# Circular convolution on raw images with the norm's scale applied afterwards, and a reordered opening

### What is the reference?

```python
# first half: global circular convolution down the columns (kernel 56x1), one filter per channel
g   = group_norm(x, 32 groups) + meta_pe          # meta_pe: one value per channel and row
out = depthwise_conv(concat(g, g[:, :, :-1]), weight) + bias
x   = x + out
# second half, per token (pixel) over 96 channels
xs  = group_norm(x) as tokens;  xn = layernorm(xs) * ln_g + ln_b
mid = silu(xn @ fc1_w + fc1_b) @ fc2_w + fc2_b
q, k, v = xs @ qkv_w, per head, q and k normalised
o   = normalise(0.5 * v + (q @ (k.T @ v)) / pi) + mid     # k.T @ v in the kernel: running sum over tokens
x   = x + o @ proj_w + proj_b
```

### What does the change do?

The convolution is linear, so the scale and shift of the first norm are no longer applied ahead of it. Images are copied as they came into the piece buffers (by DVE, ACT or POOL, as a table says) and sent forward without waiting for statistics; `back` multiplies the result by the scale. Shift, position and bias become one value per channel and row (`offsets`): for images 0 and 1 POOL adds it to the image, for images 2 and 3 it is two more filter rows against ones in the piece. POOL makes the convolution of the position out of 7 products. The filter comes in four blocks, after images 0 and 1; the weights of the second half are loaded behind it. The opening holds only the first pair's convolution, then `back` of image 0 with the copies and `fwd` of image 2, then the first of image 3. Rest of image 3, `back` of image 1 and the whole second convolution go to gaps of the slots (six gaps a slot now instead of four; place 13 is slot 2, place 32 is slot 5). The `keep` steps ahead of conv parts are gone, others are fewer.

```diff
-KEEP = dict(mean=4, var=3, fwd=1, conv=3, back=4)
+KEEP = dict(mean=3, var=3, fwd=1, back=2)
+COPIER = {0: "APAPDDD", 1: "DPDPDPD", 2: "APAPAPA", 3: "PPPPPPA"}
 def opening():
...
+    steps = products[:4] + stats("in", 0)
+    steps += ahead(quads("copy", 0), quads("fwd", 0), 2) + products[4:]
+    second = ahead(quads("copy", 1), quads("fwd", 1), 2)
+    steps += [aggr] + second[:6] + [mean] + second[6:10] + [var] + second[10:] + [("pos",), scale, ("add", 0)]
+    parts = conv_parts(FIRST_GROUP)
+    steps += parts[:2] + stats("in", 1)[:4] + parts[2:3] + stats("in", 1)[4:] + parts[3:4]
...
+    steps += [("setup", 0)] + parts[9:10] + [("setup", 1)] + parts[10:11] + [("setup", 2)] + parts[11:] + [("setup", 3)]
+    third = ahead(quads("copy", 2), quads("fwd", 2), 2)
+    for q in range(QUADS):
+        steps += kept([("back", 0, q)]) + [("stats", "mid", 0, q - 1)] * (q > 0) + third[2 * q:2 * q + 2]
+    fourth = ahead(quads("copy", 3)[:4], quads("fwd", 3)[:3], 2)
...
-FILL_GAPS = (1, 4, 7, 9)
+FILL_GAPS = (1, 3, 4, 7, 9, 11)
 PARTS = [
-    (conv_parts(1)[FILLING:], 0, 2),
-    (quads(["back"], 1), 1, 2),
...
+    (stats("in", 3), [0, 0, 1, 1, 2, 3, 3]),
+    (quads("copy", 3)[4:], [0, 2, 3]),
+    (quads("fwd", 3)[3:], [0, 2, 4, 5]),
+    (gn_steps("in", 2), [0, 1, 3, 5]),
+    (gn_steps("in", 3), [6, 7, 9, 10]),
+    (quads("back", 1), [6, 8, 10, 11, 12, 15, 17]),
+    (stats("mid", 1), [7, 9, 11, 12, 13, 16, 18]),
+    (conv_parts(SECOND_GROUP), [13, 14, 16, 18, 19, 20, 22, 24, 26, 28, 30, 32]),
+    (quads("back", 2), [34, 36, 38, 40, 42, 44, 46]),
+    (quads("back", 3), [58, 64, 70, 76, 82, 86, 90]),
...
         def _(sp):
+            sp.dma_start(filt[:], filter_d).then_inc(s_vecs, 16)
             (image 0, constants)
+            sp.dma_start(x1[:, 1, :], x_d[1]).then_inc(s_load[1], 16)
+            for b in range(CIRC_BLOCKS):
+                (two copies of the filter block)
             (weights of the second half; image 2; image 3; offsets rows into the filter)
...
         def conv(g, p):
-                if not is_early(("conv", g, p)):
-                    keep_clock(dst, KEEP_LATE)
-                pe.matmul(dst[0:C, 0:1], ident[0:C, 0:C], ident[0:C, 0:1], start=True, stop=True)
-                        mm = pe.matmul(dst[r:r + S, N * k:N * k + N], circ[r:r + S, c, :], xt[r:r + S, c, w:w + N],
+                        mm = pe.matmul(dst[r:r + S, N * k:N * k + N], circ[r:r + rows, c, :], xt[r:r + rows, c, w:w + N],
...
         def conv_add(i, q):
-                                         scalar=vecs[:, 4:5], in1=quad_rows(i, q), op0=ALU.add, op1=ALU.add).then_inc(s_back_out, 1)
+                                         scalar=gn_a["in"][:, i, :], in1=quad_rows(i, q), op0=ALU.mult, op1=ALU.add).then_inc(s_back_out, 1)
...
-            def add_position(i, q):
+            def add_offsets(i):
+                for t in range(QUADS):
+                    nc.gpsimd.tensor_tensor(part, part, spread(offsets[:, i, n * t:n * (t + 1)], S), ALU.add).then_inc(s_added, 1)
```

More of the change, by code:

```diff
@@ L117 @@
 CONV_PARTS = C // CONV_CH
-XG_RING, SCALE_AHEAD = 4, 2
+XG_RING = 3
+FIRST_GROUP, SECOND_GROUP = 0, 1
 SECOND = 64
+FILTER_ROWS = (S, S + 2)
 CTOK = SECOND + S
+XTOK = SECOND + S + 2
 COLUMNS = (0, SECOND)
+CIRC_BLOCKS = 4
+BLOCK_CH = C // CIRC_BLOCKS
+R_TAPS, R_POS = 0, 2 * S
+R_COLS = R_POS + S
+PRODUCTS = 7
 LAG_QKV, LAG_FC2, LAG_KEY, LAG_A, LAG_FOLD, LAG_QA = 1, 2, 2, 2, 3, 9
@@ L168 @@
 PIECES = [(0, 2), (2, 4), (4, 6), (6, 7)]
-GN_STEPS = ["aggr", "mean", "var", "shift"]
+GN_STEPS = {"in": ["aggr", "mean", "var", "scale"], "mid": ["aggr", "mean", "var", "shift"]}
 def gn_steps(norm, image):
-    return [(step, norm, image) for step in GN_STEPS]
+    return [(step, norm, image) for step in GN_STEPS[norm]]
 def stats(norm, image):
     return [("stats", norm, image, t) for t in range(QUADS)]
-def quads(kinds, image):
-    return [(kind, image, q) for q in range(QUADS) for kind in kinds]
@@ L185, in columns, with quads @@
[L185 to L199, removed]
+def quads(kind, image):
+    return [(kind, image, q) for q in range(QUADS)]
@@ L202, in conv_parts @@
+COPIER = {0: "APAPDDD", 1: "DPDPDPD", 2: "APAPAPA", 3: "PPPPPPA"}
 def conv_parts(group):
     return [("conv", group, p) for p in range(CONV_PARTS)]
[L206 to L214, removed]
-KEEP = dict(mean=4, var=3, fwd=1, conv=3, back=4)
+PADDED_FIRST = ("w_qkv_hi", "w_qkv_lo", "w_1_hi", "w_1_lo", "xn_hi", "xn_lo")
@@ L239 @@
[L239 to L262, removed]
@@ L267, with ahead @@
-FILL_GAPS = (1, 4, 7, 9)
-PARTS = [
-    (conv_parts(1)[FILLING:], 0, 2),
-    (quads(["back"], 1), 1, 2),
[L271 to L281, removed]
+def ahead(copies, fwds, lead):
+    steps = []
+    for q in range(len(copies) + lead):
+        steps += copies[q:q + 1] + (fwds[q - lead:q - lead + 1] if q >= lead else [])
+    return steps
@@ new lines, in opening @@
+def opening():
+    products = [("product", j) for j in range(PRODUCTS)]
+    steps = products[:4] + stats("in", 0)
+    steps += ahead(quads("copy", 0), quads("fwd", 0), 2) + products[4:]
+    aggr, mean, var, scale = gn_steps("in", 0)
+    second = ahead(quads("copy", 1), quads("fwd", 1), 2)
+    steps += [aggr] + second[:6] + [mean] + second[6:10] + [var] + second[10:] + [("pos",), scale, ("add", 0)]
+    parts = conv_parts(FIRST_GROUP)
+    steps += parts[:2] + stats("in", 1)[:4] + parts[2:3] + stats("in", 1)[4:] + parts[3:4]
+    aggr, mean, var, scale = gn_steps("in", 1)
+    steps += [aggr] + parts[4:5] + [mean] + parts[5:6] + [var] + parts[6:7] + [scale, ("add", 1), ("pad", PADDED_FIRST)] + parts[7:9]
+    steps += [("setup", 0)] + parts[9:10] + [("setup", 1)] + parts[10:11] + [("setup", 2)] + parts[11:] + [("setup", 3)]
[3 more added lines that the diff above has]
+    fourth = ahead(quads("copy", 3)[:4], quads("fwd", 3)[:3], 2)
+    aggr, mean, var, shift = gn_steps("mid", 0)
+    last = stats("in", 2)
+    steps += [("stats", "mid", 0, QUADS - 1), ("setup", 4), aggr] + third[2 * QUADS:] + last[:1] + kept([mean]) + fourth[:4] + last[1:3]
+    return steps + kept([var]) + fourth[4:] + [shift, ("keep", KEEP_LAST)] + last[3:]
@@ L282 @@
+PLACED = sorted(((place, step) for steps, places in PARTS for place, step in zip(places, steps, strict=True)), key=lambda x: x[0])
 OPENING = opening()
@@ L388, in build @@
         gn_a = {k: sb(f"gn_a_{k}", [C, B, 1]) for k in NORMS}
-        gn_b = {k: sb(f"gn_b_{k}", [C, B, 1]) for k in NORMS}
+        gn_b = sb("gn_b", [C, B, 1])
+        gn_level, gn_std = sb("gn_level", [C, B, 1]), sb("gn_std", [C, B, 1])
         p_tok, p_ch, p_qkv0, p_qkv1, p_hid, p_root, p_conv, p_out = [
@@ L399, in root_parts @@
             return [home[0:TOK, 3 * KH * i + used.start:3 * KH * i + used.stop] for i in range(3)]
-        s_ident, s_vecs, s_const, s_circ = sem("s_ident"), sem("s_vecs"), sem("s_const"), [sem("s_circ0"), sem("s_circ1")]
+        s_ident, s_vecs, s_const, s_circ = sem("s_ident"), sem("s_vecs"), sem("s_const"), [sem(f"s_circ{b}") for b in range(CIRC_BLOCKS)]
         s_setup_pe, s_setup_dve, s_setup_act, s_setup_pool = [sem(f"s_setup_{e}") for e in ("pe", "dve", "act", "pool")]
-        s_memset, s_pad = sem("s_memset"), sem("s_pad")
+        s_memset, s_pad, s_pad_xn = sem("s_memset"), sem("s_pad"), sem("s_pad_xn")
         s_load0 = [sem(f"s_load0_{p}") for p in range(len(PIECES))]
@@ L406, in build @@
         s_store = sem("s_store")
-        s_gn_st, s_gn_mv, s_gn_mean, s_gn_far, s_gn_e, s_gn_var, s_gn_ve, s_gn_a, s_gn = [
-            {k: sem(f"s_gn_{n}_{k}") for k in NORMS} for n in ("st", "mv", "mean", "far", "e", "var", "ve", "a", "ab")]
-        s_scaled, s_pe_s, s_xg, s_fwd, s_fwd_out = sem("s_scaled"), sem("s_pe_s"), [sem(f"s_xg{k}") for k in range(XG_RING)], sem("s_fwd"), sem("s_fwd_out")
+        s_gn_st, s_gn_mv, s_gn_mean, s_gn_far, s_gn_e, s_gn_var, s_gn_ve, s_gn_a = [
+            {k: sem(f"s_gn_{n}_{k}") for k in NORMS} for n in ("st", "mv", "mean", "far", "e", "var", "ve", "a")]
+        s_gn = sem("s_gn")
+        s_product, s_conv_pe, s_filt_sum, s_level, s_offset, s_added, s_offset_rows = [
+            sem(f"s_{n}") for n in ("product", "conv_pe", "filt_sum", "level", "offset", "added", "offset_rows")]
+        s_xg, s_fwd, s_fwd_out = [sem(f"s_xg{k}") for k in range(2 * XG_RING)], sem("s_fwd"), sem("s_fwd_out")
         s_conv, s_conv_out, s_back, s_back_out = sem("s_conv"), sem("s_conv_out"), sem("s_back"), sem("s_back_out")
@@ L494, in xg_place, with xg_turned, loaded, copy_quad @@
         def xg_place(i, q):
-            number = QUADS * i + q
-            return number % XG_RING, number // XG_RING + 1
+            number = QUADS * (i // 2) + q
+            return XG_RING * (i % 2) + number % XG_RING, number // XG_RING + 1
+        def xg_turned(i, q):
+            number = QUADS * (i // 2) + q - XG_RING
+            return quad_count(2 * (number // QUADS) + i % 2, number % QUADS) if number >= 0 else 0
         def xg_quad(i, q):
```

(123 more changed lines are left out.)

88 lines of the change are left out of this document (38 added, 50 removed).

### Where does the old version spend its time?

One profiled execution on the slowest core, in us unless ns is written; L12 is line 12 of the kernel. 1 busy time (PEld: TensorE's weight loads), 2 busy tenths in 40 slices (PEclk: granted clock), 3 DMA queues, 4 the chain that ended last, 5 costly groups with the idle time before them and its releaser, 6 DMA issues.

```text
span 368.5 us, 8019 instructions; the slowest of 8 cores (365.5 to 368.5 us)
## 1 busy us (share of the span) xinstructions
PE 336.2 (91%) x2689; PEld 264.3 (72%) x2689; DVE 291.1 (79%) x866; ACT 254.1 (69%) x549; POOL 239.8 (65%) x307
## 2 busy tenths in 40 slices
PE   7596998998998999989899997999999799998895
PEld 2463777885886777767788885888777578786752
DVE  6378477653689899998898898988788877879795
ACT  1278458634787888868888876788888588875342
POOL 9145123002278998887799977669988688897151
PEclk9758899999999999999999999999999999999999
DMA  7998300000000000000000000004000000400017
GB/s 197 224 172 182 87 2 3 2 4 2 2 1 3 0 3 1 2 0 0 4 0 3 0 3 1 2 0 133 0 3 1 3 0 0 133 1 2 0 41 222
DMA packets 3443, 13.22 MB, mean 36 GB/s; under 512 B 1244, under 2 KB 1948, under 8 KB 2716
## 3 DMA queue, kind: packets, MB, share of 16 engines
q1 hardware_dynamic: 3404, 12.72, 14.3%
HBM read 7.91 MB, written 4.82 MB: 35 GB/s over the span
## 4 chain that ended last, share of the span: by engine, by line
PE 59%; DVE 13%; POOL 10%; issue 8%; ACT 5%; DMA 2%; SPq 1%; DVEq 0%; POOLq 0%; ACTq 0%
PE p_ch L629 4%; PE p_out L846 4%; PE p_hid L748 3%; PE p_out L798 3%; PE p_hid L749 3%; PE p_hid L750 3%; PE p_out L750 3%; PE p_out L748 3%; PE p_out L749 3%; PE p_tok L770 3%; PE p_qkv L748 2%; PE p_root L702 2%; PE p_qkv L750 2%; PE p_qkv L749 2%; DMA b<-in_fc_b 2%
## 5 line engine op out<-in xcount | busy, mean ns | idle before, releaser
L518 POOL TENSOR_TENSOR hid_lo<-hid,hid_hi 128x512 fp32r<-128x512 f32 (+1 forms) x49 | 61.8, 1279 | 1.6 <-ACT hid_hi L1359 1.5
L1352 ACT ACTIVATE hid<-p_hid,b 128x512 f32<-128x512 f32 (+1 forms) x75 | 51.1, 682 | 16.8 <-PE p_hid L750 14.5
L1345 ACT ACTIVATE first<-p_qkv 128x192 f32<-128x192 f32 x98 | 32.1, 327 | 28.3 <-PE p_qkv L750 27.1
L1359 ACT CAST hid_hi<-hid 128x512 fp32r<-128x512 f32 (+1 forms) x75 | 46.4, 620 | 3.7 <-PE p_out L750 2.4
L1498 POOL TENSOR_TENSOR xn_lo<-xn,xn_hi 96x512 fp32r<-96x512 f32 (+1 forms) x25 | 31.3, 1254 | 20.0 <-ACT xn_hi L1329 19.7
L1489 POOL TENSOR_TENSOR ln_r<-ln_ve,pool_k 128x4 f32<-128x4 f32 (+1 forms) x25 | 24.9, 995 | 19.3 <-DVE ln_ve L1069 18.3
L748 PE MATMUL p_hid<-xn_lo,w_hi 128*128 128x512 f32 (+1 forms) x75 | 32.7, 436 | 0.0
L629 PE MATMUL p_ch<-idle 128*128 128x512 bf16 x89 | 30.3, 454 | 1.2 <-DVE idle L955 1.2
L748 PE MATMUL p_qkv<-w_qkv_lo,xn_hi 128*128 128x288 f32 x98 | 31.3, 319 | 0.1
L1085 DVE TENSOR_REDUCE ss<-first 128x32 f32<-128x384 f32 x49 | 26.8, 546 | 5.7 <-ACT first L1346 5.5
L1346 ACT COPY first<-p_qkv 128x192 f32<-128x192 f32 x98 | 31.1, 317 | 0.0
(11 more groups left out here) (214 smaller groups left out, 975.7 us busy)
## 6 DMA issues: line engine op xcount, KB each, us to landing
x<-in_x SPq DMA_DIRECT2D x3, 1176.0 KB, 20.3
shared<-in_circ SPq DMA_DIRECT2D x2, 1176.0 KB
out<-x SPq DMA_DIRECT2D x2, 1176.0 KB, 6.3
out<-x SPq DMA_DIRECT2D x1, 1104.0 KB, 4.8
x<-in_x SPq DMA_DIRECT2D x3, 336.0 KB, 4.4
out<-x SPq DMA_DIRECT2D x5, 192.0 KB, 3.3
hid<-in_fc_w SPq DMA_DIRECT2D x2, 144.0 KB, 5.4
const<-in_consts SPq DMA_DIRECT2D x1, 208.0 KB, 4.5
```

The lines of the kernel that those rows point to most:

```text
L518: ops.tensor_tensor(hid_lo[:, m, w], hid[:, m, w], hid_hi[:, m, w].bitcast(F32), ALU.subtract).then_inc(s_hid_lo[m], 1)
L1345: nc.scalar.activation(sqr[:, k, :], src[0:TOK, 0:2 * C], ACT.Square, scale=ROOT_SCALE)
L1352: nc.scalar.activation(hid[:, m, 0:width(n)], p_hid[:, 0:width(n)], ACT.Silu, bias=b_1[:, m:m + 1]).then_inc(s_silu, 1)
L1359: nc.scalar.copy(hid_hi[:, m, 0:width(n)], hid[:, m, 0:width(n)]).then_inc(s_hid_hi, 1)
```

### What were the times without the change?

| | |
|---|---|
| time, three runs | median 373.65 us (372.24, 373.65, 401.35) |
| the profiled execution's own time | 371.01 us |
| its span, slowest core | 368.5 us (cores 365.5 to 368.5) |
| busy: PE / DVE / ACT / POOL | 336.2 / 291.1 / 254.1 / 239.8 us |
| share of the span | 91% / 79% / 69% / 65% |
| granted TensorE clock per core | 0.967 to 0.981 |
| HBM traffic, first five of 40 slices | 197, 224, 172, 182, 87 GB/s |
| `keep` matmuls (L629) up to 145 us | 30.3 us on p_ch and 2.4 us on p_conv |

### What did the forecast say?

The prediction took a chain of short steps on all engines to bind the opening and TensorE the slots. From 373.65 us, less 26 for the earlier slot 0, plus 12 given back, it forecast 359.5 us, range 351 to 367.

### Faster or slower?

Slower: a run takes 0.79% more time than it did.

The changed kernel takes 374.62 us (median of 20 runs) against 371.65 us for the kernel before on the same chips: ratio 1.0079, 95% interval 1.0062 to 1.0097. It is slightly slower. The profiled execution took 373.9 us, its span is 371.9 us on core 0, and the cores now lie far apart: 363.1 to 371.9 us (365.5 to 368.5 before).

A forecast was written before the change was run, and what follows sets the result against it.

The forecast's parts named there:

- a forecast gain of 26 us: Opening: slot 0 starts at about 59 us instead of 85.5 us, taking 26 us off the kernel.
- a forecast give-back of 12 us: Slots: moved convolution parts (8.3 us), four forward pieces (about 2 us) and crowding (2 us) add 12 us.
- Slot 0 starts 26 us earlier, at 59 us: Opening: images 0 and 1 go forward as they land, so slot 0 starts at about 59 us.
- the term of the 12 first convolution parts at 1.04 us: Opening: first convolution starts near 24 us; its 12 parts, with the weights' preparation among them, end near 39 us.
- the 19 us forecast: Opening, after the first convolution: seven rounds of back take about 13 us, the second norm's chain 6 us.
- The slots give back 12 us: Slots: work moved onto TensorE, plus crowding, returns 12 us of the 26 us gained.
- crowding may cost 2 us: Slots 0 to 5: crowding may cost 2 us over TensorE's own 10 us of moved work.
- What the forecast had priced as TensorE's own work: Slots: eight more convolution parts cost 8.3 us of TensorE and four forward pieces about 2 us.
- TensorE binds the slots: Slots: TensorE is the limit, busy 193.5 of 210 us, with VectorE at 173.9 us close behind.
- The strongest way to the other side: Slots: one PSUM bank, parts waiting for ScalarE's eviction, 35 us of stalls, about 382 us; slower by over 2%: 0.05.

### Why was the prediction wrong?

The prediction was 359.5 us, clearly faster; measured were 374.6 us, slightly slower (1.0079). The main cause: the change made slot 0 start only 17.2 us earlier, and slots 0 to 3 took 17.8 us longer (52.1 against 34.2 us). A forecast gain of 26 us came out at 17 us, by convolution parts at half clock with a stop of TensorE among them, and a forecast give-back of 12 us came out at 20.6 us, mostly by waits in the first slots. Besides, the sum began at 373.65 us, a median of three that lay 2 us above the median of 20.

- **"Slot 0 starts 26 us earlier, at 59 us": the mechanism was right, its size was not.** It started at 68.3 us on the slowest core. The step that failed was the term of the 12 first convolution parts at 1.04 us, ended by 39 us. The first part started at 26 us (24 forecast), but the parts took 1.5 to 1.7 us at a granted clock that averaged 0.56, with a stop of 2.3 us among them, and the last of them ended at 53 us with the weights' preparation in between. That is 14 us late; slot 0 was only 9 us late since the way back and the second norm took 15 us and not the 19 us forecast, so one miss hid part of the other. The forecast took a price measured at full clock, in the midst of fillers that the change removes, after all loads were in. Two things took the full clock away. It was at half from 10 to 31 us already, which held the first three parts at 1.5 us or more; with fillers ahead of the forward pieces and the parts it was full again by 19 us, and the first parts took 0.97 us. And it fell again after the stop.

  The stop is TensorE short of instructions: with images 2 and 3 loaded later, and nothing else changed, it vanished, all cores started slot 0 at 62 to 63 us (some 6 us of the 9), and the kernel took 369.1 us. Adding fillers in place of that left the stop and the clock after it, and the kernel at 375.4 us. That the late image loads themselves held back the instruction block is read from the transfer's start (27 to 28 us against 30 to 32 us), from TensorE's going on 1.3 to 1.6 us after its end on each core, and from this one edit; what in the queues orders them wasn't looked at further.
- **"The slots give back 12 us": this failed, in the term "crowding may cost 2 us".** The stretches from slot 0 on gave back 20.6 us (17.8 + 4.4 - 3.0 + 1.4). Most of what exceeds the forecast is the norm steps of images 2 and 3, priced at some us of VectorE's time only. They use almost none of TensorE, but TensorE waits for each in its fixed order. With these steps left out, slots 0 to 3 fell from 52 to 53 us to 45 to 46 us, with the kernel at 367 to 369 us. Some 4.5 us of that is one instruction: VectorE's 56-element `offsets` took 3.1 us beside a run of GpSimd's. With it moved to ScalarE, where it takes 0.45 us, slots 0 to 3 were 4.5 us shorter and the kernel, with the late loads, took 365.8 us (0.9835). What the forecast had priced as TensorE's own work held where the slots are full: slots 4 to 8, with five of the eight moved parts in them, took 4.4 us longer.
- **"TensorE binds the slots": not in slots 0 and 1 after the change.** It was busy 14.9 of 26 us there. The 92% that the prediction read (193.5 of 210 us) was the mean of the late, full slots. The kernel before was as busy in its first slots (32.1 of 35 us), which held no steps of the norms of images 2 and 3. That few tiles are in flight there, so that little other work stands between a small step and the next, is an argument and was not tested.
- **The strongest way to the other side, each late convolution part waiting for ScalarE's eviction of the one PSUM bank, wasn't it.** That the steps are chained through a single bank was seen rightly, but none of TensorE's waits on ScalarE in slots 0 to 8 was longer than 1.1 us; the long ones (4.3 and 2.9 us) were on VectorE.
- Still open: the other 11 us that slots 0 to 3 take over those before. Only three of the eight moved parts and the four forward pieces lie in these slots, and the 8 filler matmuls that the kernel before had there (2.4 us) are gone, so TensorE's own work explains some 3 us at full clock. With the norm steps left out, TensorE was idle 8.6 us there against 2.9 us before, and one stretch of half clock of 10 us, between 66 and 85 us, was left. Nearly all cores keep such a stretch, of 3 to 14 us, in every variant. With three more waiting fillers a step in the slots one core lost it, and its slots still took 56.5 us (the kernel 380.2 us), so the waits themselves would have to go; which of them, no run told apart. Some cores also show a half clock of 3 to 7 us near 165 us and of 3 us near 345 us, which the trace of the kernel before doesn't show on any core; its cause wasn't sought. In the fastest kernel, with late loads and the offsets on ScalarE, the five cores that have it took 363.0 to 364.0 us and the three without it 357.9 to 359.5 us, so it goes with some 4 us there.

### What carries over to other kernels?

Price a moved step by what the engine in order waits for behind it, not by its busy time: where the pipeline isn't yet full, a 0.25 us instruction held up for 3 us stopped TensorE for 4.3 us. When dense strings of small matmuls are moved up among the loads, look whether their instructions still arrive, and hold back loads that aren't needed yet; a price read at full clock holds only where the clock will still be full. Then ask first what stopped the engine, and only then about the clock: fillers didn't mend the loss here, neither in the opening nor in the slots.

### What did the runs show of the hardware?

- A dense string of 56x56 matmuls (32 matmuls and as many weight loads in 1 us) outran its 16 KB instruction blocks while image data filled the DMA engines: stops of 0.9 to 3.5 us in mid-part, at the same matmul on all eight cores, none after the loads were held back. With fillers ahead of the parts the stops were 1.5 to 4.4 us.
- Eight cores with one program differ by what follows such a stop: on cores 0, 6 and 7 the clock stayed at its lower level (1.2 of 2.4 GHz) for 20 us after it, on cores 3, 4 and 5 for 7 us, on core 2 for 3 us, somewhat later, and on core 1, with the shortest stop (0.9 us), it didn't fall before slot 0. Slot 0 started at 68.3 to 68.9, 62.7 to 63.5, 62.1 and 60.8 us. On core 0 TensorE was busy for all of the 20.5 us at the lower level.
- Beside a run of three GpSimd `tensor_tensor`, VectorE's 96x56 instruction took 3.13 us (`tensor_scalar`) and 3.16 us (`scalar_tensor_tensor`), and ended with the run, not with the first of its instructions; beside one alone it took 0.70 and 0.73 us. With GpSimd idle the like of it took 0.25 us. ScalarE did the same in 0.45 us in the midst of such a run.
